# Newton steps of a fast-weight layer: from padded 128x128 blocks to 32x32 tiles on row quarters

**Profile.** How to read it: one execution, slowest core, us unless ns; L and a number is a source line. 1 busy time by engine, 2 the same in 40 slices (tenths; PEclk the granted TensorE clock), 3 DMA queues, 4 the chain that set the end, 5 groups by cost and what they waited for, 6 DMA issues and landing times. The chain is left out here.

```text
span 1592.6 us, 24218 instructions
## 1 busy us (share of the span) xinstructions
PE 1184.2 (74%) x9146; PEld 797.5 (50%) x9230; DVE 923.1 (58%) x2071; ACT 675.4 (42%) x1176; POOL 598.5 (38%) x652
## 2 busy tenths in 40 slices
PE   3479779689451987247799989798988998528881
PEld 1268568468451987113344445344534443228881
DVE  4548658647462334667667776767675774123334
ACT  3434334333130443023466656555664666313330
POOL 4532532430556523532441045223523203134564
PEclk9679889889755999558899999999999999659996
DMA  7000590300202333111101010101001000222314
GB/s 262 24 5 8 84 84 8 126 4 8 76 32 92 97 107 96 59 26 47 40 10 27 8 34 2 34 21 34 8 11 31 24 18 18 77 80 75 113 64 124
DMA packets 118196, 83.53 MB, mean 52 GB/s; under 512 B 19520, under 2 KB 108736, under 8 KB 117696
## 3 DMA queue, kind: packets, MB, share of 16 engines
q1 hardware_dynamic: 109376, 64.10, 16.7%
q0 software_dynamic: 8704, 17.88, 3.3%
HBM read 35.60 MB, written 41.62 MB: 48 GB/s over the span
## 5 line engine op out<-in xcount | busy, mean ns | idle before, releaser
L2129 DVE TENSOR_REDUCE att_mx<-att_ps 128x1 f32<-128x512 f32 (+3 forms) x608 | 383.2, 660 | 158.3 <-PE att_ps L2008 78.6
L1856 ACT ACTIVATE att_prob<-att_ps 128x1024 f32<-128x1024 f32 (+3 forms) x384 | 297.9, 810 | 231.0 <-PE att_ps L2024 105.2
L2005 PE MATMUL att_ps<-att_kT,att_q1T 128*128 128x512 bf16 (+3 forms) x715 | 218.2, 340 | 44.6 <-DVE att_mx L2129 31.9
L2021 PE MATMUL att_ps<-att_q2T,att_kT 128*128 128x512 bf16 (+3 forms) x737 | 184.1, 328 | 7.0 <-ACT att_prob L1856 2.4
L2005 PEld LDWEIGHTS att_ps<-att_kT,att_q1T 128*128 128x128 bf16 x768 | 72.2, 98 | 213.4 <-DVE att_mx L2129 144.8
L2035 PE MATMUL att_pso<-att_prob,att_v 128*32 128x512 f32 (+3 forms) x1536 | 167.5, 509 | 2.7 <-ACT att_oT L1850 1.9
L1384 DVE TENSOR_TENSOR moe_hid<-moe_gated,moe_ps_u 128x256 f32<-128x256 f32 (+1 forms) x128 | 62.3, 487 | 154.4 <-ACT moe_gated L1159 119.4
L1705 POOL CAST att_qm_rows<-att_nm 128x32 bf16<-128x32 f32 x48 | 15.7, 327 | 319.0 <-DVE att_nm L2138 314.8
L1092 POOL DMA_INDIRECT returned<-moe_ys,moe_to_token x80 | 83.2, 1040 | 59.2 <-ACT moe_ys L1149 37.3
L1084 POOL DMA_INDIRECT slots<-moe_rows,moe_place_i x80 | 77.4, 968 | 67.8 <-DVE moe_place_i L1344 32.7
L2021 PEld LDWEIGHTS att_ps<-att_q2T,att_kT 128*128 128x128 bf16 x768 | 72.8, 99 | 52.4 <-ACT att_prob L1856 12.3
(11 more groups left out here) (355 smaller groups left out, 2534.0 us busy)
## 6 DMA issues: line engine op xcount, KB each, us to landing
slots<-fw_zeros SPq DMA_DIRECT2D x2, 5120.0 KB, 32.5
moe_xs<-slots SPq DMA_DIRECT2D x16, 322.5 KB, 3.0
moe_xs<-slots SPq DMA_DIRECT2D x16, 320.0 KB
returned<-fw_zeros SPq DMA_DIRECT2D x2, 2048.0 KB, 9.2
late_xb<-x SPq DMA_DIRECT2D x8, 512.0 KB, 5.1
att_kT<-att_kT_all SPq DMA_DIRECT2D x64, 64.0 KB
moe_fetched<-returned SPq DMA_DIRECT2D x8, 512.0 KB, 5.4
results<-moe_ys SPq DMA_DIRECT2D x16, 192.0 KB
```

The costliest lines, as they stand in the source:

```text
L1856: nc.scalar.activation(prob[(2 * n + pair) % 4][:, :, 0:size], pair_scores(pair, size), ACT.Exp, scale=SCORE_SCALE).then_inc(exp_done, 1)
L2005: last = nc.tensor.matmul(scores[:, k], q1T[t % 2][:, j * P:(j + 1) * P], kT[t][h + k][:, 512 * c:512 * c + size], start=not masked_at_onc ...
L2021: last = nc.tensor.matmul(scores[:, h], kT[t][2 * pair + h][:, i * P:(i + 1) * P], q2T[t % 2][:, first:first + size], start=not masked_at_ ...
L2129: nc.vector.reduce_max(mx[:, c, j, h:h + g], ps1[unit % 2][:, 0:g * size].rearrange("p (g n) -> p g n", g=g), AX.X).then_inc(max_done, 1)
```

**Old kernel.**

| | us |
|---|---|
| median of 3 runs | 1518.84 (1515.34 to 1519.5) |
| span of the profiled execution | 1592.6 |
| first layer in it | 0 to about 427 |
| chunk 1, from turn_state to turn_state | 178.49 to 294.66 |

**Computes.**

```python
def newton_schulz5(G):
    X = X / (jnp.linalg.norm(X, axis=(1, 2), keepdims=True) + 1e-07)
    for a, b, c in NS_COEFFS:                # five
        A = X @ jnp.swapaxes(X, 1, 2)        # 32x32
        Bm = b * A + c * (A @ A)
        X = a * X + Bm @ X
...
gq = silu(W0 @ q); o = W1 @ (gq * (W2 @ q))              # output with the old weights
dw1, dw0, dw2 = gradients of W1, W0, W2 over the chunk, weighted by learning rates
W0 = renorm(W0 + newton_schulz5(dw0), n0)                # W1, W2 likewise
```

**Modification.**

- Newton works on unpadded 32x32 blocks. grams: 48 matmuls of a 64x32 tile of Y with itself (one per group, batch, head); ACT copies the result to A, DVE makes B = c*A + b*I from PSUM (linear, only with scalars and a small identity eye_b); quadratics: 48 matmuls B*A on 32x32 tiles; DVE adds a*I and writes M; new_y: 48 matmuls X*M for the new Y. X itself comes from turning Y by 6 transposes (turn_y) and is only needed for the next new_y. The masks, T1, the padding and the staggering by groups go.
- The phases are no longer staggered: all three groups are one phase on every engine.
- The projections of chunk c+1 stand ahead of the Newton steps (4 before the fro matmul, 4 behind it), and query(c, 0) stands in iteration 0. The turns of q, k, v stand behind the steps, in banks that these have left.
- raw, xT and squares move to memory that the expert weights' high and low parts take later; so POOL's split of those waits for the last turn.
- ACT's normalize(c+1) stands, two tiles at a time, behind each batch's pair in the backward pass of chunk c; before the first chunk it is gone. DVE's statistics(c+2) stand in one piece between the fro copy and X. On POOL rsqrt(c+2) stands behind the norms' root. The absolute value of the rates goes from DVE to ACT.

```diff
-                for g in range(3):
-                    new_y(g, lambda b: ident[:]).then_inc(xy_psum, 1)
+                start_y()
                 for it in range(IT):
...
+                    pe.wait_ge(y_act, step + 1)
+                    pe.wait_ge(y_dve, step + 1)
+                    grams()
                     if it == 0:
+                        pe.wait_ge(raw_done, (c + 2) * CT)
+                        query(c, 0)
+                    else:
+                        turn_y()
+                    pe.wait_ge(a_done, 2 * (step + 1))
+                    pe.wait_ge(bm_done, 2 * step + 1)
+                    quadratics()
                     if it == 1:
+                        query(c, 1)
+                    if it in (2, 4):
+                        output(c, it // 2)
+                    pe.wait_ge(bm_done, 2 * step + 2)
...
+                    new_y(range(3) if it < IT - 1 else range(2))
                     if it == 0:
+                        output(c, 0)
+                    if it == 2:
+                        query(c, 2)
...
+            def quadratics():
+                for g in range(3):
+                    for b in range(BATCH):
+                        for h in range(H):
+                            at, k = quadrant(h), 2 * g + b // 2
+                            last = nc.tensor.matmul(banks[quadrant(h), b, DH * g:DH * g + DH], A[at, b % 2, k], B[at, b % 2, k], start=True, stop=True)
...
@@ vector, chunk c @@
                 nc.vector.tensor_copy(fro[:], banks[:, 0, 0:12]).then_inc(fro_done, 1)
-                query_product(c, 0)
+                if c + 2 <= LAST:
+                    statistics(c + 2)
                 dve.wait_ge(root_done, c + 1)
@@ scalar @@
-            normalize(1)
...
                     nc.scalar.activation(hb[s], gate_up[:, :, 256:512], ACT.Copy).then_inc(tanh_done, 1)
+                    normalize(c + 1, range(2 * b, 2 * b + 2))
```

More of the change, by code:

```diff
@@ L491, in output, with start_y, grams @@
                 last.then_inc(o_psum, 1)
-            def new_y(g, m):
+            def start_y():
+                for n in range(2):
+                    for j in range(3):
+                        first = P * (3 * n + j)
+                        last = nc.tensor.transpose(banks[:, 4 + n, P * j:P * j + P], X[:].rearrange("p g b n -> p (g b n)")[:, first:first + P], ident[:])
+                last.then_inc(newton_psum, 1)
+            def grams():
+                for g in range(3):
+                    for b in range(BATCH):
+                        for h in range(H):
+                            y = Y[side(b), g, b // 2, DH * h:DH * h + DH]
+                            k = DH * (2 * g + b // 2)
+                            last = nc.tensor.matmul(banks[quadrant(h), b % 2, k:k + DH], y, y, start=True, stop=True)
+                last.then_inc(newton_psum, 1)
@@ L495, in new_y, with new_w1 @@
+            def new_y(groups):
+                for g in groups:
+                    for b in range(BATCH):
+                        for h in range(H):
+                            k = DH * (2 * g + b // 2)
+                            last = nc.tensor.matmul(banks[side(b), 2 + h, k:k + DH], X[quadrant(h), g, b, :], M[quadrant(h), b, g], start=True, stop=True)
+                last.then_inc(newton_psum, 1)
+            def new_w1():
                 for b in range(BATCH):
-                    k = 256 + P * (b // 2)
@@ L497, in new_y @@
-                    last = nc.tensor.matmul(banks[side(b), 3 + g, k:k + P], X[:, g, b, :], m(b), start=True, stop=True)
-                return last
+                    for h in range(H):
+                        last = nc.tensor.matmul(banks[quadrant(h), 0, HID * b:HID * b + HID], M[quadrant(h), b, 2], X[quadrant(h), 2, b, :], start=True, stop=True)
+                last.then_inc(newton_psum, 1)
             pe.wait_ge(weights_in, 6 * 16)
@@ new lines, in _ @@
+                    if it == 3 and c + 1 < LAST:
+                        rates(c + 1)
+                    if it == 4:
+                        query_product(c, 2)
+                    for e in range(2):
+                        dve.wait_ge(a_done, 2 * step + e + 1)
+                        last = linear(it, e)
+                    last.then_inc(bm_done, 1)
+                    if it == 0:
+                        sums_of_rows(c + 1, 1)
+                    if it == 1:
+                        sums_of_heads(c + 1, 0)
@@ L798, in _ @@
+                own = state[:, 0:2].rearrange("p g (k h i) -> p h (g k) i", k=2, i=DH)
+                nc.vector.tensor_tensor(own, own, banks[:, 2:6, 0:128].rearrange("p h (a i) -> p h a i", i=DH), ALU.add).then_inc(state_added, 1)
                 dve.wait_ge(norm_root, c + 1)
@@ L832, in expert_weights @@
     wd = sb("wd")
+    with nc.sbuf_tensor("expert_before", [P, 4 * EXPERTS * 2 * P], F32) as before:
+        pass
     parts = {n: sb(n, F32R) for n in ("wg_hi", "wg_lo", "wu_hi", "wu_lo")}
```

287 lines of the change are left out of this document (144 added, 143 removed).

**After the run.** The kernel now needs 3.3% less time.

The changed kernel takes 1468.53 us (median of 4 runs, 1462.81 to 1472.04) against 1517.81 (1515.34 to 1519.5) for the kernel before in the same session: ratio 0.9671, 95% interval 0.9646 to 0.9695. It is 49 us faster; 55 were forecast. The profiled execution has a span of 1461.0 us at a mean granted clock of 0.86; it was the fastest of the four (1462.81).

What follows compares the result with a forecast made beforehand. No engine fills the span; PE's work on blocks a quarter wanted sets the first layer's loops. 73 (three chunks) + 9.7 (start) - 24.6 (added wait) = 58.1 us, scaled to 55: 1464 us, range 1438 to 1520.

Steps and rivals of the forecast that it cites:

- The loops: The five Newton iterations of each chunk: 43.5 us where they took 66.85, 23.3 saved a chunk.
- The scale: The profiled execution's 58.1 us gain taken in proportion to the median, 1518.84 / 1592.6 = 0.954: 55 us.
- The added wait: Chunk 1, ahead of X: DVE's statistics wait for load_rows(3) behind the tags in SP's queue; 24.6 us lost once.
- The phases: Each Newton phase of 48 small matmuls on PE: 12 packs, 1.5 us, or 2.8 at the low clock.
- pack time: Time p for four small matmuls on PE: 0.105 us at 2.4 GHz, 0.215 at the low clock.
- third rival: Packs of eight in grams and new_y, less switching: 0.6 us off each phase, 1438 us; chance 0.08.
- second rival: Four row tiles writing one bank serialise quadratics: 3.8 us more, 15 times, 1518 us; chance 0.05.
- The clock: PE's granted clock in the Newton loops: above 0.9 in chunks 0 and 2 if the forecast is right.
- first rival: Clock low through the Newton steps: 25.5 us a chunk, 1533 us; chance 0.12 throughout, 0.15 partly (half: 1500).
- Iteration 1's wait for the squares: Half of sums_of_heads, ahead of M on DVE, waits for ACT's squares: 2.1 us a chunk.
- Ahead of the loops: X to first grams, less the fro matmul's later place: 1.0 us saved a chunk, between -1 and 2.
- Start: Before the first backward pass: 7.4 us from moving normalize, 2.3 from the absolute value; 9.7 saved.

**Why the prediction was right, and where only by luck.**

- **The range and the sign**: shorter loops and a shorter start, less one stall, make the kernel faster, as forecast: 52.9 us of the profiled execution against 58.1, in the medians 49 against 55. That the sums are so near is in part luck. The loops gave 15.8 us less than the 69.9 forecast; the stretches ahead of them gave 9.1 more, and the start 1.8 more.
- **The scale**: the prediction multiplied its sum by 0.954, because the profiled span of the kernel before is 73.8 us above the median. Nearly all of that excess lies behind the first layer. From the first load of late_xb to the end that execution took 1162.4 us, against 1084.0 in the changed kernel and 1087.0 in the kernel before with normalize moved. So a gain in the first layer had no reason to be scaled; the factor took 3 us off the forecast and by luck brought it nearer.
- **The added wait**: right in place, cause and size: DVE idle for 23.6 us, where the prediction's own times (wanted near 211, landed at 234.7) give 23.7. Without the wait grams begin 20.9 us earlier (statistics moved) or 25.6 (tags moved), against the 24.6 forecast. What the step missed is what waiting bought. It took the stall as a pure loss, so that avoiding it would give 23; avoiding it gave 10 with the statistics moved, and nothing with the tags moved. The prediction asked what the wait is for, but not what the zeros and tags do to work that runs beside them. Which of the two holds SP's queue stays open: no run has one without the other.
- **The phases**: the term of 1.5 us was too large: 1.01 to 1.17 at the full clock, 1.5 to 1.6 at the low. The pack time behind it had no row of its own: two rows of different tile shapes gave p and t only by setting their pack times equal, so they could not show that 32 and 64 columns cost the same either. Some of what the third rival said (more than four tiles at once, or less in switching) must be true; which, no run shows. Four row tiles in one bank are no obstacle: the quadratics write so and take 1.01 us, and grams, whose two row tiles write different banks, take the same. So the second rival is out, and the rule that the prediction quotes beside it doesn't hold for these tiles.
- **The loops**: 43.5 us predicted, 51.4, 44.1 and 49.0 measured. Chunk 1's agreement is luck, errors that cancel: shorter phases against a clock of 0.77 and 2.7 us of issue gaps. Chunk 0 adds 4.0 us of gaps and 2.0 for z ahead of B, chunk 2 adds 5.8 of gaps. The gaps, 17.9 us in the three loops, are the term that failed: the prediction put nothing for them. It counted what the 144 small matmuls of an iteration take on the array, and not that they are three times as many instructions to be fetched. I also took chunk 1's saving for all three; the loops of before were 68.3, 66.9 and 63.5.
- **The clock**: "above 0.9 in the loops of chunks 0 and 2" was wrong, 0.72 and 0.80. The first rival's mechanism is there in part, its price is not: the phases at the low clock cost 1.5 and not 2.8.
- **Iteration 1's wait for the squares**, 2.1 us: oversized. PE is busy with query(c, 1) then and waited for M only 0.47 us in chunk 0 and 0.79 in chunk 1.
- **Ahead of the loops**: 4.3 and 3.9 us saved in chunks 0 and 2, where I had 1.0. I had weighed only the step from X to grams; no run takes the rest apart.
- **Start**: 11.5 against 9.7; 7.5 of it is normalize, as said.

**What to carry to other kernels.**

Splitting a matmul into small tiles multiplies instructions, so look at the instruction queue and at PE's idle time "issue" before counting only time on the array. A transfer of many small pieces, zeros of 512 bytes and tags of four, cost twice here: it held SP's queue for 31 us and more, and beside a loop of small matmuls it left PE without instructions for up to 6 us at a time. Put such a transfer where no engine runs through its program quickly and nobody waits for the queue behind it. When a wait disappears and the time doesn't, compare the next stretch: here 25.6 us saved ahead of the loop were 26.0 lost in it.

**What the hardware showed that was not expected.**

- PE ran dry of instructions in loops of fp32 matmuls on 32-column tiles (96 records in 1.0 us): gaps of 0.2 to 2.2 us, each of those over 0.7 us in the changed kernel ending 2.2 to 2.8 us after a 16 KB fetch began. In bfloat16, with half the records in two of three phases, they all but vanished. Why chunk 1's loop, with no tags beside it, has fewer of them (2.7 to 5.5 us) than the loops of chunks 0 and 2 (4.9 to 10.2) in each of these kernels is open.
- With the DMA engines full the longest gaps were 4.3 to 6.2 us, beside 512-byte zeros (two over 5 us with the tags behind load_rows(3)) as beside four-byte tags.
- The issue of the tags held SP 30.6 to 35.2 us behind chunk 0 or load_rows(3) and 43.9 to 46.3 us in the start-up, about as long as the zeros issued ahead of them were moving; the four loads behind them then took 20 us to issue, where they take 2 with a free queue.
- The granted clock in these loops was 0.63 to 0.89 of full, though PE was busy 69 to 85% of each but one (59%); the loops of the kernel before, busy 95 to 97%, had 0.98 to 1.00.
